# Low halves of tiles 6 and 12 moved from VectorE to GpSimd in a gated cross-attention block

## The chip, the cores and the metric

One core of a Trainium2 chip runs the whole program. The metric is device time in microseconds (us), median of several runs. Engines are named as the profile names them: PE is TensorE's matmul side, PEld its weight loads, ACT is ScalarE, DVE is VectorE, POOL is GpSimd, SP is SyncE, which issues the DMAs.

## The reference, cut to what matters

Input x is 8 rows of 256 tokens by 256 features; the context is 8 rows of 1601 tokens by 256. One layer does gated attention and then a small mixture of experts:

```python
ln_out = _ln(_layernorm(x), ln_w, ln_b)
q, k, v = fp8_linear(ln_out) ...        # 8 groups, 2 heads each, 128 wide; q and k layer-normed per head
core = softmax(q k^T / sqrt(128)) v     # over the 256 tokens themselves
kx, vx = split(cond @ w_kv_x.T)         # over the 1601 context tokens, kx layer-normed
xout = softmax(qx kx^T / sqrt(128)) vx
x = x + tanh(g_xattn) * fp8(concat(core, xout)) @ wproj.T * scale
x = x + tanh(g_ffn) * (shared expert + top-1 of 8 experts)(_layernorm(x))
```

The change is in the attention only. In it the exponentials p = exp(score) are multiplied with v in three fp16 products: p_hi v_hi, p_hi v_lo and p_lo v_hi, where p_hi is p in fp16 and p_lo = p_f - p_hi (p_f being p in float32) the low half that fp16 lost.

## The kernel before

The attention is a sequence of 64 bodies, one for each row b and group g (at = b * 8 + g), called one after another by `plan`. A body walks over NT = 15 tiles of keys: tiles 0 and 1 are the 256 tokens themselves, tiles 2 to 14 the context (the last has 65 rows). For tile k, PE makes `score` (128 keys by 512 queries), ACT takes the exponential twice (L756 writes p_f, L757 writes p_hi), one of DVE (`low`, L979) and POOL (L1136) subtracts to get p_lo, and PE multiplies with the values into `o_ps` (`pv`, L650 to L652, twelve matmuls). Before the change DVE makes p_lo of the even tiles (8 of 15) and POOL that of the odd ones (7 of 15). The buffers p_f, p_hi and p_lo have three slots each (RING = 3), and `exp(k)` waits until `pv(k - 3)` is done.

Beside its own 15 tiles a body does the preparation for the next one and the projections for the one after that, as small jobs hung on the 15 steps by hand:

```python
STEP_JOBS = {0: ["ST0", "ST1"], 1: ["KV6"], 2: ["MS0", "KT0"], 3: ["MX0"], 4: ["KV0"], 5: ["MX4", "SP0"], 6: ["MS1", "KT1"],
             7: ["KV1", "SP1"], 8: ["MX1", "KV2"], 9: ["OT", "MX3"], 10: ["NS"], 11: ["KV3"], 12: ["KV4", "MX6", "MX5"],
             13: ["MX2", "MX7"], 14: ["KV5", "NC"]}
```

Each job takes one of two PSUM slots of `work` in turn: PE fills it, and ACT and DVE, or one of them, empty it; PE may start a job only when the job two places before has been emptied. The jobs that matter here: KV (context tokens to k and v: PE L560; ACT L703 and L704; DVE v_lo L884, which frees the slot, and bn_stats L887), SP (own tokens to q, k, v: PE L547; ACT L695 and L697; DVE v_lo L875, which frees the slot, and bn_stats L878), MX and MS (largest scores: PE L580 or L585; DVE reduces L910 or L915), KT and ST (transposes: PE L573 or L567; ACT L715 or L708; DVE L905 or L895 and L897).

Each engine has its own instruction stream in the order of the steps. At step k PE does `scores(k + 2)`, the jobs of the step, then `pv(k)`. ACT does `exp(k + 1)`, then its part of the jobs. DVE does `low(k + 1)`, then its part of the jobs, then pieces of two chains that turn statistics into mean and 1/sigma with Newton steps (L178 to L184, L162 to L166). The late chain runs whole at step 3, after the reduce of MX0, on 7 columns; POOL's `scale_keys(1)` (L1114) waits for it at step 5. The other chain is spread over steps 8 to 11 (7, 5, 2 and all remaining pieces), interleaved with eight products `bent` (L950). POOL does its p_lo first at each step, then at step 1 and 6 the rounding of the outputs (L1082, L1086), at step 5 `scale_keys(1)`, at step 6 `piece_lo` (L1151, the split of an expert's weights), at step 13 `key_terms` and `scale_keys(0)`.

Bodies differ a little by group: g = 2, 3, 4 and 7 are plain; g = 0 adds the output projection of the row before; g = 1 adds the layer norm of the next row's tokens on DVE; g = 5 adds their rounding on DVE and POOL; g = 6 adds their transposes. g = 5 and 6 add the split of the next row's context. After the 64 bodies the experts' part follows; nothing in it is changed.

Of the kernel before, what the change touches and what calls it, by code (L numbers as in the profile page):

```python
# [36 lines left out]
NT = ST + CT  # L37
# [41 lines left out]
def rows_of(t):  # L79
    return LAST if t == CT - 1 else P  # L80
# [107 lines left out]
def attention_block(nc, a, x1_dram, inv_smooth, slots, w_split):  # L188

    with ExitStack() as ctx:  # L190
# [3 lines left out]
        def sem(name):  # L194
            return ctx.enter_context(nc.semaphore(name))
# [272 lines left out]
        plo_dve = sem("plo_dve")  # L468
        plo_pool = sem("plo_pool")
# [22 lines left out]
        PIECE_HI_STEP, PIECE_LO_STEP = 5, 6  # L492
        CTX_STEPS = {G - 3: (0, 9, 13), G - 2: (1, 4, 6)}
        SCALE_STEPS = {12: (0, 4), 13: (4, 9), 14: (9, 10)}
        DVE_LO = 8
        POOL_LO = NT - DVE_LO

        def released(jobs):

# [21 lines left out]
        class PE(Body):  # L521
# [111 lines left out]
            def pv(self, k):  # L633
                pe, ap, a_ = self.pe, self.ap, self.at
                t = k - ST
                r = P if k < ST else rows_of(t)
                if k == 0:
                    pe.wait_ge(o_free, a_ * 2 + 1)
                if k == ST:
                    pe.wait_ge(o_free, a_ * 2 + 2)  # L640
                if k % 2 == 0:
                    pe.wait_ge(plo_dve, a_ * DVE_LO + (k // 2 + 1))
                else:
                    pe.wait_ge(plo_pool, a_ * POOL_LO + (k // 2 + 1))
                first, final = k in (0, ST), k in (ST - 1, NT - 1)
                for j in range(4):
                    o = o_ps[:, j // 3, (j % 3) * VW:(j % 3) * VW + VW]
                    ph = p_hi[0:r, k % RING, j * P:(j + 1) * P]
                    pl = p_lo[0:r, k % RING, j * P:(j + 1) * P]
                    nc.tensor.matmul(o, ph, v_hi[0:r, ap, k, :], start=first and j in (0, 3), stop=False, skip_group_check=True)  # L650
                    nc.tensor.matmul(o[:, 0:D], ph, v_lo[0:r, ap, k, :], start=False, stop=False, skip_group_check=True)  # L651
                    last = nc.tensor.matmul(o, pl, v_hi[0:r, ap, k, :], start=False, stop=final, skip_group_check=True)  # L652
                last.then_inc(p_free, 1)

            def body(self, b, g, jobs, attend=True, prep=True, proj=True, ot=True, phase_a=False, pj=False):
                self.index(b, g)
                self.ot = self.at
                self.nc_job = jobs.back(1)
                steps = body_jobs(attend, prep, proj, ot, proj and g == G - 2, pj)
                for k, names in enumerate(steps):  # L660
                    if attend and k + LEAD < NT:
                        self.scores(k + LEAD)
                    if prep and k + LEAD >= NT:
                        self.scores(k + LEAD - NT, 1)
                    for name in names:
                        self.job(name, jobs)
                    if attend:
                        self.pv(k)
# [127 lines left out]
        class DVE(Body):  # L796
# [219 lines left out]
            def body(self, b, g, jobs, attend=True, prep=True, proj=True, ot=True, phase_a=False, pj=False):  # L1016
                self.index(b, g)
                self.pj = b - 1
                first = phase_a and not attend
                normed = first or (g == 1 and not (isinstance(b, int) and b == B - 1))  # L1020
                tokens = self.norm_tokens() if normed else iter(())
                steps = body_jobs(attend, prep, proj, ot, proj and g == G - 2, pj)
                if first:
                    for _ in tokens:
                        pass
                    for st in range(ST):
                        self.token_magnitudes(st)
                    for part in range(len(CTX_PARTS)):
                        self.split_ctx(part)
                for k, names in enumerate(steps):  # L1030
                    if k == 0 and attend and ot:
                        if proj and g == G - 2:
                            self.dve.wait_ge(rq_done, (b + 1) * ST + ST)
                        self.round_outputs(self.at - 1)
                    if attend and k % 2 == 1:
                        self.low(k + 1)
                    if prep and k + 1 == NT:
                        self.low(0, 1)
                    if attend and k == ST:
                        if ot:  # L1040
                            self.dve.wait_ge(ro_sum, self.at)
                        self.take_outputs(0, g)
                    for name in names:
                        self.job(name, jobs)
                    if prep and k == LATE_CHAIN_STEP:
                        for _ in self.norms(self.pr, 1):
                            pass
                    if proj:
                        for _ in range(SELF_CHAIN.get(k, 0)):
                            if next(self.chain, "done") == "done":  # L1050
                                break
                    if attend and k >= 5:
                        next(tokens, None)
                    if attend and phase_a and k in MAG_STEPS:
                        self.token_magnitudes(MAG_STEPS.index(k))
                    if attend and proj and g in CTX_STEPS and k == CTX_STEPS[g][2] and (phase_a or g == G - 2):
                        self.split_ctx(CTX_STEPS[g][0])
                if attend:
                    assert next(tokens, None) is None
                    self.take_outputs(1, g)  # L1060
                if first:
                    self.dve.wait_ge(slots_cleared, 16)
# [12 lines left out]
        class Pool(Body):  # L1075
# [48 lines left out]
            def body(self, b, g, jobs, attend=True, prep=True, proj=True, ot=True, phase_a=False, pj=False):  # L1124
                pool = self.pool
                self.index(b, g)
                steps = body_jobs(attend, prep, proj, ot, proj and g == G - 2, pj)
                if phase_a and not attend:
                    for n in range(2 * ST):
                        self.round_tokens(n // 2, n % 2)  # L1130
                for k, names in enumerate(steps):
                    if attend and k % 2 == 0 and k + 1 < NT:
                        m = k + 1
                        r = P if m < ST else rows_of(m - ST)
                        pool.wait_ge(exp_done, self.at * NT + (m + 1 + EXP_CREDIT))
                        nc.gpsimd.tensor_tensor(p_lo[0:r, m % RING, :], p_f[0:r, m % RING, :], p_hi[0:r, m % RING, :],  # L1136
                                                ALU.subtract).then_inc(plo_pool, 1)
                    if prep and k == LATE_NORM_STEP:
                        pool.wait_ge(stat_step, self.pr * STAT_STEPS + STAT_STEPS)
                        self.scale_keys(1)  # L1140
                    if proj and k == KEY_STEP:
                        pool.wait_ge(stat_step, self.pq * STAT_STEPS + STAT_STEPS // 2)
                        self.key_terms()
                        self.scale_keys(0)
                    if attend and ot and k == 1:
                        self.round_sum(yo[:], self.at - 1, ro_mag, ro_sum)
                    if attend and ot and k == 6:
                        self.round_difference(ro[:], self.at - 1, ro_sum, ro_done)
                    if attend and k == PIECE_LO_STEP:
                        pool.wait_ge(piece_hi_done, self.at + 1)  # L1150
                        nc.gpsimd.tensor_tensor(piece_lo[:], piece[:], piece_hi[:], ALU.subtract).then_inc(piece_lo_done, 1)  # L1151
                    if attend and phase_a and k in ROUND_STEPS:
                        for n in ROUND_STEPS[k]:
                            self.round_tokens(n // 2, n % 2)
                    for name in names:
                        jobs.step()
# [749 lines left out]
```

## Time and profile before

| What | Value |
|---|---|
| Median of 3 runs | 3710.53 us (3710.39 to 3721.86) |
| The profiled execution, its own time | 3698.06 us |
| Its span, first to last instruction | 3696.3 us |
| Mean granted TensorE clock | 0.949 of full speed |
| Busiest engines by share of the span | DVE 83%, PE 79% |

The profiled execution is 0.34% shorter than the median of the runs. Busy shares are averages over the setup, the 64 bodies and the experts' part; which engine is waited for has to be read stage by stage.

### The profile page before, as it was taken

The page shows a single profiled execution, that of the slowest core. Times are in us where ns is not written, and L with a number is a line of the kernel's source. Part 1 is how long each engine was busy: PE and PEld are TensorE (multiplying, and loading weights), DVE is VectorE, ACT ScalarE, POOL GpSimd, SP SyncE. Part 2 cuts the span into 40 slices and gives each one's busy share as a digit, 9 for nine tenths or more (in the row PEclk, how much of TensorE's full clock was granted, in tenths as well). Part 3 has the DMA queues.
Part 4 walks back from the last instruction along what each step waited for, and adds up shares of the span by engine and source line. Part 5 has one row for each costly group of instructions (what it writes and reads, how often), then busy time and mean ns, then how long its engine had stood idle before and what let it go on. Part 6 is the DMA issues. An engine that isn't in the chain of part 4 may idle for free. (4 is left out here: it accounts for less than half of the span.)

```text
span 3696.3 us, 81865 instructions
## 1 busy us (share of the span) xinstructions
PE 2926.5 (79%) x27075; PEld 2121.2 (57%) x27075; DVE 3083.6 (83%) x8637; ACT 2114.7 (57%) x4696; POOL 1313.7 (36%) x1445
## 2 busy tenths in 40 slices
PE   0578878787878878787878878787878878888677
PEld 0356656565656656565656656565656656666454
DVE  6689888899979898889979888899979898988523
ACT  0356665566646665566646665566646666666222
POOL 2124343334423343334324433334324343334222
PEclk9899999999989999999989999999989999999898
DMA  5000000000000001000000000000000000000512
GB/s 195 29 9 17 17 26 27 17 17 26 20 24 17 17 26 33 10 17 26 20 24 17 17 26 27 16 17 26 20 24 17 17 26 23 17 12 19 185 58 78
DMA packets 83410, 115.56 MB, mean 31 GB/s; under 512 B 7328, under 2 KB 67616, under 8 KB 82208
## 3 DMA queue, kind: packets, MB, share of 16 engines
q1 hardware_dynamic: 81440, 105.86, 9.1%
q8 instruction: 238, 3.90, 0.4%
q0 software_dynamic: 1536, 4.20, 0.3%
q14 instruction: 196, 1.61, 0.1%
HBM read 83.54 MB, written 26.49 MB: 30 GB/s over the span
## 5 line engine op out<-in xcount | busy, mean ns | idle before, releaser
L1136 POOL TENSOR_TENSOR p_lo<-p_f,p_hi 128x512 f16<-128x512 f32 x448 | 530.2, 1184 | 1684.5 <-ACT p_hi L757 1683.8
L650 PE MATMUL o_ps<-v_hi,p_hi 128*128 128x129 f16 (+1 forms) x3840 | 720.3, 224 | 202.3 <-DVE p_lo L979 155.7
L652 PE MATMUL o_ps<-v_hi,p_lo 128*128 128x129 f16 (+1 forms) x3840 | 719.3, 224 | 0.0
L651 PE MATMUL o_ps<-v_lo,p_hi 128*128 128x128 f16 (+1 forms) x3840 | 717.8, 223 | 0.0
L703 ACT ACTIVATE raw_k<-work 128x256 f32<-128x256 f32 (+1 forms) x448 | 165.0, 368 | 871.8 <-PE work L560 871.3
L756 ACT ACTIVATE p_f<-score 128x512 f32<-128x512 f32 (+1 forms) x960 | 570.8, 595 | 27.8 <-PE score L631 16.5
L757 ACT ACTIVATE p_hi<-score 128x512 f16<-128x512 f32 (+1 forms) x960 | 577.5, 602 | 0.0
L560 PE MATMUL work<-wkv_hi,ctx_hi 128*128 128x256 f16 (+1 forms) x1664 | 480.2, 289 | 122.0 <-DVE selfT_lo L897 71.8
L650 PEld LDWEIGHTS o_ps<-v_hi,p_hi 128*128 128x128 f16 (+1 forms) x3840 | 382.1, 100 | 265.4 <-DVE p_lo L979 166.5
L910 DVE TENSOR_REDUCE mx<-work 128x1 f32<-128x834 f32 x512 | 508.4, 1013 | 6.6 <-DVE xt L831 3.4
L979 DVE TENSOR_TENSOR p_lo<-p_f,p_hi 128x512 f16<-128x512 f32 (+1 forms) x512 | 466.8, 912 | 24.3 <-ACT p_hi L757 13.5
L560 PE MATMUL work<-wkv_lo,ctx_hi 128*128 128x256 f16 (+1 forms) x1664 | 476.6, 286 | 0.0
L560 PE MATMUL work<-wkv_hi,ctx_lo 128*128 128x256 f16 (+1 forms) x1664 | 475.2, 286 | 0.0
L651 PEld LDWEIGHTS o_ps<-v_lo,p_hi 128*128 128x128 f16 (+1 forms) x3840 | 382.4, 100 | 24.9 <-issue 0.3
L652 PEld LDWEIGHTS o_ps<-v_hi,p_lo 128*128 128x128 f16 (+1 forms) x3840 | 382.8, 100 | 0.0
L629 PE MATMUL score<-selfT_hi,kxT_hi 128*128 128x512 f16 (+1 forms) x832 | 327.1, 393 | 26.9 <-issue 16.4
L631 PE MATMUL score<-selfT_hi,kxT_lo 128*128 128x512 f16 (+1 forms) x832 | 327.5, 394 | 0.0
L630 PE MATMUL score<-selfT_lo,kxT_hi 128*128 128x512 f16 (+1 forms) x832 | 327.2, 393 | 0.0
L580 PE MATMUL work<-kxT_hi,selfT_hi 128*128 128x417 f16 x1024 | 267.9, 344 | 74.9 <-DVE v_lo L884 70.5
L560 PEld LDWEIGHTS work<-wkv_hi,ctx_hi 128*128 128x128 f16 (+1 forms) x1664 | 173.3, 104 | 241.8 <-DVE selfT_lo L897 100.5
L884 DVE TENSOR_TENSOR v_lo<-work,v_hi 128x256 f16<-128x256 f32 (+1 forms) x448 | 179.5, 401 | 154.3 <-ACT v_hi L704 144.4
L1114 POOL TENSOR_TENSOR raw_k<-raw_k,rstd 128x762 f32<-128x762 f32 (+1 forms) x128 | 201.0, 1571 | 199.9 <-DVE rstd L166 199.9
(256 smaller groups left out, 6644.2 us busy)
## 6 DMA issues: line engine op xcount, KB each, us to landing
smooth<-inv_smooth SPq DMA_DIRECT2D x64, 256.0 KB, 3.4
piece<-in_w_experts SPq DMA_DIRECT2D x64, 216.0 KB, 3.1
w_split<-piece_hi SPq DMA_DIRECT2D x64, 108.0 KB, 2.7
w_split<-piece_lo SPq DMA_DIRECT2D x64, 108.0 KB, 3.1
ctx_in<-in_ctxT SPq DMA_DIRECT2D x8, 833.0 KB, 4.5
w_stage<-in_w_self SPq DMA_DIRECT2D x8, 768.0 KB, 6.8
ctx_in<-in_ctxT SPq DMA_DIRECT2D x8, 768.0 KB, 4.5
ew_hi<-w_split SPq DMA_DIRECT2D x1, 6048.0 KB, 24.9
```

The lines of the kernel that those rows point to most:

```text
L560: last = nc.tensor.matmul(o, (ctx_hi, ctx_hi, ctx_lo)[part][:, c, t * P:t * P + r], (wkv_hi, wkv_lo, wkv_hi)[part][:, c, bass.ds(wg * 2 * ...
L629: nc.tensor.matmul(o, k_hi, q_hi, start=True, stop=False)
L630: nc.tensor.matmul(o, k_hi, q_lo, start=False, stop=False)
L631: nc.tensor.matmul(o, k_lo, q_hi, start=False, stop=True).then_inc(scores_done, 1)
L650: nc.tensor.matmul(o, ph, v_hi[0:r, ap, k, :], start=first and j in (0, 3), stop=False, skip_group_check=True)
L651: nc.tensor.matmul(o[:, 0:D], ph, v_lo[0:r, ap, k, :], start=False, stop=False, skip_group_check=True)
L652: last = nc.tensor.matmul(o, pl, v_hi[0:r, ap, k, :], start=False, stop=final, skip_group_check=True)
L756: nc.scalar.activation(p_f[0:r, k % RING, :], s, ACT.Exp, scale=SCALE)
L757: nc.scalar.activation(p_hi[0:r, k % RING, :], s, ACT.Exp, scale=SCALE).then_inc(exp_done, 1)
L910: nc.vector.tensor_reduce(mx[:, j % 2, 4 + j // 2:5 + j // 2], spans, AX_XY, ALU.max).then_inc(free, 1)
L979: nc.vector.tensor_tensor(p_lo[0:r, k % RING, :], p_f[0:r, k % RING, :], p_hi[0:r, k % RING, :], ALU.subtract)\
L1136: nc.gpsimd.tensor_tensor(p_lo[0:r, m % RING, :], p_f[0:r, m % RING, :], p_hi[0:r, m % RING, :], ALU.subtract).then_inc(plo_pool, 1)
```

## The change

POOL makes the low halves of tiles 1, 3, 5, 6, 7, 9, 11, 12 and 13 (nine of 15), DVE those of the other six (0, 2, 4, 8, 10 and 14). POOL's subtraction for tile 6 stands at its step 5, ahead of `scale_keys(1)`, that for tile 12 at its step 11. The waits of `pv` count accordingly. No other work is added, removed or moved.

```diff
         SCALE_STEPS = {12: (0, 4), 13: (4, 9), 14: (9, 10)}
-        DVE_LO = 8
-        POOL_LO = NT - DVE_LO
+        POOL_TILES = (1, 3, 5, 6, 7, 9, 11, 12, 13)
+        DVE_TILES = tuple(k for k in range(NT) if k not in POOL_TILES)
...
-                if k % 2 == 0:
-                    pe.wait_ge(plo_dve, a_ * DVE_LO + (k // 2 + 1))
+                if k in DVE_TILES:
+                    pe.wait_ge(plo_dve, a_ * len(DVE_TILES) + (DVE_TILES.index(k) + 1))
                 else:
-                    pe.wait_ge(plo_pool, a_ * POOL_LO + (k // 2 + 1))
+                    pe.wait_ge(plo_pool, a_ * len(POOL_TILES) + (POOL_TILES.index(k) + 1))
...
-                    if attend and k % 2 == 1:
+                    if attend and k + 1 in DVE_TILES:
                         self.low(k + 1)
...
-                    if attend and k % 2 == 0 and k + 1 < NT:
+                    if attend and k + 1 in POOL_TILES:
                         m = k + 1
                         r = P if m < ST else rows_of(m - ST)
                         pool.wait_ge(exp_done, self.at * NT + (m + 1 + EXP_CREDIT))
```

## Rows read from the trace of the kernel before

**Rows 1.** The page's part 1: busy us, share of the span, instructions.

```profile
PE 2926.5 (79%) x27075; PEld 2121.2 (57%) x27075; DVE 3083.6 (83%) x8637; ACT 2114.7 (57%) x4696; POOL 1313.7 (36%) x1445
```

**Rows 2.** Waits, all engines: who waited for whom, us in total, times, longest.

```profile
PE o_ps L650 <- DVE p_lo L979: 155.7, 57, 4.8
...
PE work L547 <- DVE v_lo L884: 85.9, 63, 3.0
...
DVE v_lo L884 <- ACT v_hi L704: 144.4, 196, 3.3
```

**Rows 3.** Timeline of a plain body (g = 4), steps 4 and 5.

```profile
1647.63 0.62 ACT L757 ACTIVATE p_hi<-score 128x512 f16<-128x512 f32 x1
...
1648.43 0.17 DVE L165 SCALAR_TENSOR_TENSOR st_c<-st_c,st_d 128x7 f32<-128x7 f32 x1
...
1648.88 1.67 POOL L1114 TENSOR_TENSOR raw_k<-raw_k,rstd 128x889 f32<-128x889 f32 x1 [2.94 <-DVE rstd L166]
...
1648.95 0.43 DVE L884 TENSOR_TENSOR v_lo<-work,v_hi 128x256 f16<-128x256 f32 x1
...
1649.43 0.28 PE L547 MATMUL work<-w_self,xq_hi 128*128 128x260 f16 x1 [1.18 <-DVE v_lo L884]
...
1649.68 1.41 DVE L979 TENSOR_TENSOR p_lo<-p_f,p_hi 128x512 f16<-128x512 f32 x1
...
1651.02 1.01 DVE L910 TENSOR_REDUCE mx<-work 128x1 f32<-128x834 f32 x1
...
1651.69 0.36 ACT L697 ACTIVATE v_hi<-work,cols 128x128 f16<-128x128 f32 x1
...
1652.08 0.35 DVE L875 SCALAR_TENSOR_TENSOR v_lo<-work,cols,v_hi 128x128 f16<-128x128 f32 x1
```

**Rows 4.** Timeline of the last body of this kind (row 7, g = 5), same step.

```profile
3340.54 0.36 ACT L697 ACTIVATE v_hi<-work,cols 128x128 f16<-128x128 f32 x1
...
3340.94 0.35 DVE L875 SCALAR_TENSOR_TENSOR v_lo<-work,cols,v_hi 128x128 f16<-128x128 f32 x1
```

**Rows 5.** Timeline of the plain body, step 3: POOL's tile 5, DVE's chain.

```profile
1644.78 1.16 POOL L1136 TENSOR_TENSOR p_lo<-p_f,p_hi 128x512 f16<-128x512 f32 x1 [2.71 <-ACT p_hi L757]
...
1645.00 0.96 DVE L178 TENSOR_TENSOR st_a<-stats 128x7 f32<-128x7 f32 x1
```

**Rows 6.** Timeline of the plain body, steps 9 to 11: tiles 10, 11 and 12.

```profile
1663.64 0.60 ACT L757 ACTIVATE p_hi<-score 128x512 f16<-128x512 f32 x1
...
1664.32 1.21 POOL L1136 TENSOR_TENSOR p_lo<-p_f,p_hi 128x512 f16<-128x512 f32 x1 [3.60 <-ACT p_hi L757]
...
1664.35 0.17 DVE L165 SCALAR_TENSOR_TENSOR st_c<-st_c,st_d 128x16 f32<-128x16 f32 x1
1664.55 1.13 DVE L950 SCALAR_TENSOR_TENSOR bent<-raw_self,mean,gain 128x128 f32<-128x128 f32 x1
...
1665.22 0.57 ACT L757 ACTIVATE p_hi<-score 128x512 f16<-128x512 f32 x1
...
1665.61 0.68 DVE L979 TENSOR_TENSOR p_lo<-p_f,p_hi 128x512 f16<-128x512 f32 x1
...
1669.72 0.69 DVE L979 TENSOR_TENSOR p_lo<-p_f,p_hi 128x512 f16<-128x512 f32 x1
...
1671.55 0.42 DVE L884 TENSOR_TENSOR v_lo<-work,v_hi 128x256 f16<-128x256 f32 x1 [1.14 <-ACT v_hi L704]
```

**Rows 7.** Timeline of a body with g = 5, before its tile 10.

```profile
1715.31 0.57 ACT L757 ACTIVATE p_hi<-score 128x512 f16<-128x512 f32 x1
...
1716.15 0.17 DVE L164 TENSOR_TENSOR st_c<-rstd 128x16 f32<-128x16 f32 x1
...
1717.09 0.69 DVE L979 TENSOR_TENSOR p_lo<-p_f,p_hi 128x512 f16<-128x512 f32 x1
```

**Rows 8.** Two plain bodies by window: PE, PEld, DVE, ACT, POOL busy, then PEclk.

```profile
1635.30:1682.80 47.50, 41.17 (x397) 30.09 (x396) 41.97 (x123) 31.12 (x71) 17.92 (x21) 0.96 0.05 17
1788.30:1834.10 45.80, 39.45 (x396) 29.27 (x395) 42.73 (x123) 31.09 (x70) 17.88 (x21) 1.00 0.06 17
```

## The prediction

> **What bounds the kernel now.** I read the page's part 1 first: DVE is the busiest engine (83%) ahead of PE (79%), and POOL is at 36% [rows 1]. That invites moving work from DVE to POOL, but a share says nothing of when. So next the waits of PE: its two largest waits that recur are for DVE, namely `pv(10)` for DVE's p_lo of tile 10 (155.7 us) and SP0 for the v_lo of KV0 (85.9 us in 63 waits, once a body) [rows 2]. Neither is for tile 6 or 12. The third view is the timeline of a plain body, engine by engine, around the two instructions that leave DVE and the two that arrive on POOL. The same offsets, to some 10 ns, recur from body to body, so one body stands for many.
>
> Around tile 6: DVE ends its late Newton chain, does v_lo of KV0 (1648.95), and that releases PE's SP0 at 1649.43 after 1.18 us of idling. SP0 runs, ACT empties it until 1652.05 (1651.69 + 0.36), and DVE takes its own part (L875) at 1652.08, 0.03 us after ACT. In between DVE fills the time with low(6) (1.41 us) and MX4's reduce, which ends at 1652.03 [rows 3]. So the path is chain, v_lo of KV0, SP0 on PE, ACT, L875; low(6) lies beside it, exactly filling the turnaround. The last body with this step shows ACT ending at 3340.90 and L875 at 3340.94 [rows 4]; that 0.03 us holds in all 62 bodies that have the step, but for a few hundredths.
>
> Around tile 12: low(10) at 1665.61 is what `pv(10)` waits for. DVE then goes through the chain, low(12) at 1669.72, and KV3's v_lo at 1671.55, which waited 1.14 us for ACT [rows 6]. Low(12) also lies beside the path.
>
> **What the change removes.** Low(6), 1.41 us, in 62 bodies: worth nothing, since L875 cannot start before ACT's end. The cover is that turnaround; were it gone, it would be worth up to 1.41 us. MX4's slot comes free earlier, but PE is then still busy with SP0 and `pv(5)`. Low(12), 0.69 us: worth nothing where KV3's v_lo waits for ACT. In the plain bodies without that wait, PE's next stop (MX5) is for KV4's v_lo, one of the 196 that wait for ACT (144.4 us) [rows 2]. In the g = 1 bodies DVE is late throughout, and I count 0.2 us of 0.6 us (7 bodies, -1 us), because the norm_bias behind it falls into POOL's tile 13. Bounds for this term: 0 and 7 times 0.6, 4 us.
>
> **What it adds, and to whom.** A POOL p_lo takes 1.16 us [rows 5], far from POOL's limit. But look at what DVE's operations with two SBUF inputs do when they start inside one. L178 on 7 columns takes 0.96 us and ends at 1645.96, 0.02 us after POOL's tile 5 (1644.78 + 1.16); L165, as narrow, takes 0.17 us outside [rows 3, 5]. L950 takes 1.13 us and ends 0.15 us after POOL's tile 11 (1665.53) [rows 6], and low(6) itself takes 1.41 us against low(12)'s 0.69, because it runs into `scale_keys(1)`, which ends at 1650.55 [rows 3]. V_lo, whose other input is in PSUM, shows no such thing: 0.43 us inside `scale_keys(1)`, 0.42 us outside [rows 3, 6]. The trace thus shows DVE's two-input operations waiting out a POOL operation that began before them. L165 began 0.03 us after POOL's record did and was not held [rows 6]; the next one was.
>
> The Trainium skill says the same in "SBUF — State Buffer", section "Who interferes with whom": an instruction of VectorE with two SBUF inputs contends with a GpSimd instruction that reads SBUF, and whichever comes first keeps the shared ports until it is done. By that rule alone the hold here would run from L165's start to POOL's end, 1.06 us a body and 66 us in all; by the rows, where the held operation ends only 0.02 us behind POOL, it is 0.91 us.
>
> Tile 6, step by step. Its p_hi ends at 1648.25; POOL is idle then (its tile 5 ended at 1645.94 [rows 5]) and starts 0.08 us later, as it does for tile 11 (1664.24 to 1664.32 [rows 6]): at 1648.33, to end at 1649.49. DVE's L165 stands at 1648.43, 0.10 us behind, with L166 and v_lo of KV0 after it [rows 3]. Held, L165 ends at 1649.51 instead of 1648.60: +0.91 us. It pushes v_lo of KV0, hence SP0, ACT and L875, hence everything behind; `scale_keys(1)` moves with the chain and KT1 behind it as well. 62 bodies by 0.91 us are +56 us. Lower bound: L165 slips through and L166 is held, about 0.75 us, 47 us. Upper: all of 1.06 us, 66 us. The point from which it would be nothing: POOL done before 1648.43, which needs exp(6) more than a microsecond earlier.
>
> Tile 12. Its p_hi ends at 1665.79, so POOL wants to start at 1665.87, 0.26 us after low(10) began [rows 6]. Low(10) has the ports and ends at 1666.29; POOL then runs to about 1667.45 while DVE is in MX3's reduce, 1.01 us long like MX4's [rows 3] and from PSUM, until some 1667.2. The next chain step may be held 0.2 us, away from the path: 0. In the 7 bodies with g = 5 DVE is later: p_hi ends at 1715.88, POOL would start at 1715.96 and hold L164 (1716.15) until 1717.14, so that low(10), at 1717.09 now, comes 0.8 us later [rows 7]. `pv(10)` waits for it: 7 by 0.82 is +6 us. If it fell before low(10) in every body, it would be 62 by up to 1.1, +68 us; if nowhere, 0. I take the 7.
>
> **The clock.** PE now idles 2.1 us before `pv(10)`. In 21 of the 31 plain bodies the granted clock is then at its lower level (1.2 GHz) for a few us, in 10 not; such a body lasts 47.5 us at a mean clock of 0.96 against 45.8 us at 1.00 [rows 8], 1.7 us. As every body gets longer, where such a stretch falls shifts. I count an even split, 5 fewer, -8 us; none at all would be -36, all of them +17. SP0's wait grows from 1.18 to 2.1 us and could bring such stretches of its own; bound 0 to 20 bodies by 1.5, +30 us.
>
> **Sum.** +56 +6 -1 -8 = +53 us. Against the profiled execution, 3698 us, that is 3751; the median of the runs is 12.5 us above it, so I forecast 3763 us, 1.4% slower.
>
> **Rivals.** (a) The freed DVE time counts: DVE is busiest, so 62 bodies by 1.41 + 0.69 give -130 us, 3580. It would need L875 to be waiting for DVE; against it stands 0.03 us behind ACT in every body, first to last [rows 3, 4]. A milder form on the same side is that POOL's tile 6 does not hold the chain, and fewer low clock stretches remain (all 21 gone, 36 us): 3675. It decides as soon as the hold is under about 0.4 us a body, which speaks against [rows 5]. 0.08. (b) The move does nothing: both lows lie beside the path and the 7-column steps slip past POOL. 3711, within 0.3%. For it: L165 was not held once [rows 6]. Against: L178, same size, was. 0.10. (c) Tile 12 gets in ahead of low(10) in most bodies. It misses by 0.26 us now, and the margin is fixed by ACT's order behind KV2, not by anything moved. +53 + 55 by 0.8 = 3807. 0.07. (d) SP0's longer wait brings low clock in a third of the bodies: +30, 3793. 0.10. Main case 0.65, own range 3740 to 3780.
>
> **Chances.** About 0.3% (11 us) is what a measurement can tell from no change. Faster 0.08, same 0.10, slower 0.82. The range that leaves out no more than 2 in 10 goes from 3722 to 3810: it drops (a) and (b), 0.18.
>
> **What the profile after would show.** DVE L979 384 times, POOL L1136 576 times. In a plain body one of the last L165 or L166 before KV0's v_lo takes about 1.1 us instead of 0.17; PE's wait of L547 for v_lo goes from 85.9 to about 140 us; DVE idles 1.3 us before L875; L164 in g = 5 takes a microsecond. DVE's L979 falls by 134 us and the time does not. If L165 and L166 stay at 0.17, step tile 6 is wrong. If the wait of L547 grows but the time doesn't, some later slack that I did not see takes it up; the wait of `pv(10)`, which I hold to be unchanged, is where it would show.

## The result and the profile after

The changed kernel takes 3760.59 us (median of 3 runs, 3755.23 to 3765.75) against 3710.53 before: ratio 1.0125, interval 1.0088 to 1.0161, 50 us slower. The forecast was 3763. The profiled execution took 3755.23 us with a span of 3753.5, 57.2 more than the profiled one before.

The page's part 1 of the kernel after answers to [rows 1]: busy us, share of the span, instructions.

```profile
PE 2929.2 (78%) x27075; PEld 2146.2 (57%) x27075; DVE 2996.9 (80%) x8509; ACT 2113.2 (56%) x4696; POOL 1471.9 (39%) x1573
```

DVE has 128 instructions fewer, POOL 128 more. Span less PE's busy time is 824.3 us after and 769.8 before: PE idles 54.5 us longer, nearly the whole loss. Part 5 of the same page has the two groups of subtractions (line, engine, operation, count | busy us, mean ns of one | idle before, and its releaser):

```profile
L1136 POOL TENSOR_TENSOR p_lo<-p_f,p_hi 128x512 f16<-128x512 f32 x576 | 693.2, 1204 | 1749.3 <-ACT p_hi L757 1748.0
...
L979 DVE TENSOR_TENSOR p_lo<-p_f,p_hi 128x512 f16<-128x512 f32 (+1 forms) x384 | 329.4, 858 | 17.2 <-ACT p_hi L757 12.7
```

The waits of [rows 2] and two others in the kernel after (us in total, times, longest):

```profile
DVE v_lo L884 <- ACT v_hi L704: 176.7, 224, 3.3
...
PE o_ps L650 <- DVE p_lo L979: 166.4, 57, 5.7
...
DVE v_lo L875 <- ACT v_hi L697: 163.8, 121, 2.7
...
PE work L547 <- DVE v_lo L884: 144.8, 63, 4.0
...
PE work L580 <- DVE v_lo L884: 61.6, 69, 1.6
```

The same view of the kernel before has these two beside those of [rows 2]:

```profile
PE work L580 <- DVE v_lo L884: 70.5, 70, 1.6
...
DVE v_lo L875 <- ACT v_hi L697: 42.3, 61, 2.2
```

SP0's wait grew by 58.9 us, `pv(10)`'s by 10.7. L580's has shrunk by 8.9, and DVE now waits for ACT at L875 in the turnaround that low(6) used to fill.

The timeline of the same plain body (g = 4), steps 4 and 5, against [rows 3] (start, duration, instruction, idle before it and its releaser):

```profile
1665.53 0.62 ACT L757 ACTIVATE p_hi<-score 128x512 f16<-128x512 f32 x1
...
1666.22 1.15 POOL L1136 TENSOR_TENSOR p_lo<-p_f,p_hi 128x512 f16<-128x512 f32 x1 [2.39 <-ACT p_hi L757]
...
1666.33 1.06 DVE L165 SCALAR_TENSOR_TENSOR st_c<-st_c,st_d 128x7 f32<-128x7 f32 x1
...
1667.67 1.67 POOL L1114 TENSOR_TENSOR raw_k<-raw_k,rstd 128x889 f32<-128x889 f32 x1 [0.30 <-DVE rstd L166]
...
1667.74 0.42 DVE L884 TENSOR_TENSOR v_lo<-work,v_hi 128x256 f16<-128x256 f32 x1
...
1668.23 0.28 PE L547 MATMUL work<-w_self,xq_hi 128*128 128x260 f16 x1 [2.08 <-DVE v_lo L884]
...
1670.48 0.36 ACT L697 ACTIVATE v_hi<-work,cols 128x128 f16<-128x128 f32 x1
...
1670.88 0.35 DVE L875 SCALAR_TENSOR_TENSOR v_lo<-work,cols,v_hi 128x128 f16<-128x128 f32 x1 [1.39 <-ACT v_hi L697]
```

POOL's subtraction ends at 1667.37, L165, which began 0.11 us behind it, at 1667.39. From ACT's L757 to SP0 it is now 2.70 us; in [rows 3] it was 1.80. PE's idle time before SP0 is 2.08 instead of 1.18. In 48 of the 62 bodies it is this L165 that is held. In seven bodies with g = 6 it is an earlier L166 (the wait goes from 2.99 us, in two of them 2.87, to 3.95), and in seven with g = 0 an L164 that began 0.01 us behind POOL (from 1.18 to 2.28).

Steps 9 to 11 of this body, against [rows 6]:

```profile
1683.12 1.15 POOL L1136 TENSOR_TENSOR p_lo<-p_f,p_hi 128x512 f16<-128x512 f32 x1 [3.61 <-ACT p_hi L757]
...
1683.14 1.16 DVE L165 SCALAR_TENSOR_TENSOR st_c<-st_c,st_d 128x16 f32<-128x16 f32 x1
...
1684.60 0.68 DVE L979 TENSOR_TENSOR p_lo<-p_f,p_hi 128x512 f16<-128x512 f32 x1
...
1684.65 1.65 POOL L1136 TENSOR_TENSOR p_lo<-p_f,p_hi 128x512 f16<-128x512 f32 x1 [0.39 <-ACT p_hi L757]
...
1685.34 0.29 PE L650 MATMUL o_ps<-v_hi,p_hi 128*128 128x129 f16 x1 [2.35 <-DVE p_lo L979]
```

Here low(10) begins first, and it is POOL's tile 12 that is stretched: 1.65 us instead of 1.16. But L165, 0.02 us behind POOL's tile 11, was held this time; in [rows 6], 0.03 us behind, it was not, and the next operation was. `pv(10)` waits 2.35 us, not 2.13.

Two stretches of the body with g = 5, against [rows 7], the first of them DVE's, the second PE's; and PE's in the kernel before:

```profile
1735.94 1.12 DVE L164 TENSOR_TENSOR st_c<-rstd 128x16 f32<-128x16 f32 x1
...
1737.84 0.68 DVE L979 TENSOR_TENSOR p_lo<-p_f,p_hi 128x512 f16<-128x512 f32 x1
...
1738.58 0.29 PE L650 MATMUL o_ps<-v_hi,p_hi 128*128 128x129 f16 x1 [5.73 <-DVE p_lo L979]
```

```profile
1717.83 0.29 PE L650 MATMUL o_ps<-v_hi,p_hi 128*128 128x129 f16 x1 [4.77 <-DVE p_lo L979]
```

The predicted hold of L164 is there, and the wait is 0.96 us longer. The hold isn't confined to operations with two inputs either. In a body with g = 6:

```profile
1361.59 2.13 POOL L1086 TENSOR_TENSOR ro<-q_sum,q_mag 128x1024 bf16<-128x1024 f32 x1
...
1361.62 2.12 DVE L919 TENSOR_SCALAR mx_neg<-mx 128x4 bf16<-128x4 f32 x1
```

L919 has one tensor as input and 4 columns. It ends 0.02 us behind POOL; outside of POOL's operations it takes 0.17 us.

Two plain bodies after by window (columns as in [rows 8]):

```profile
1653.50:1702.00 48.50, 41.06 (x396) 30.33 (x395) 41.07 (x121) 31.09 (x71) 20.64 (x23) 0.96 0.05 16
2077.60:2124.30 46.70, 39.47 (x397) 29.38 (x395) 40.85 (x121) 31.07 (x71) 20.47 (x23) 1.00 0.06 17
```

At full clock a plain body went from 45.8 to 46.7 us, 0.9 more, which is the hold; the body in which the clock fell to 1.2 GHz for a while from 47.5 to 48.5.

### The profile page after: what moved, and what is told of

The parts are those of the page before. It is cut to its first block and busy times, and to the rows that moved or that the text cites. A ratio compares the mean times of both kernels' runs of the same rounds, so it can differ in the third digit from the quotient of the medians.

```text
span 3753.5 us, 81865 instructions
## 1 busy us (share of the span) xinstructions
PE 2929.2 (78%) x27075; PEld 2146.2 (57%) x27075; DVE 2996.9 (80%) x8509; ACT 2113.2 (56%) x4696; POOL 1471.9 (39%) x1573
## 5 line engine op out<-in xcount | busy, mean ns | idle before, releaser
L1136 POOL TENSOR_TENSOR p_lo<-p_f,p_hi 128x512 f16<-128x512 f32 x576 | 693.2, 1204 | 1749.3 <-ACT p_hi L757 1748.0
L650 PE MATMUL o_ps<-v_hi,p_hi 128*128 128x129 f16 (+1 forms) x3840 | 733.7, 227 | 210.5 <-DVE p_lo L979 166.4
L652 PE MATMUL o_ps<-v_hi,p_lo 128*128 128x129 f16 (+1 forms) x3840 | 731.3, 226 | 0.0
L651 PE MATMUL o_ps<-v_lo,p_hi 128*128 128x128 f16 (+1 forms) x3840 | 730.4, 225 | 0.0
L757 ACT ACTIVATE p_hi<-score 128x512 f16<-128x512 f32 (+1 forms) x960 | 578.0, 602 | 0.0
L560 PE MATMUL work<-wkv_hi,ctx_hi 128*128 128x256 f16 (+1 forms) x1664 | 469.8, 282 | 120.9 <-DVE selfT_lo L897 72.3
L560 PE MATMUL work<-wkv_lo,ctx_hi 128*128 128x256 f16 (+1 forms) x1664 | 467.0, 281 | 0.0
L560 PE MATMUL work<-wkv_hi,ctx_lo 128*128 128x256 f16 (+1 forms) x1664 | 465.9, 280 | 0.0
L979 DVE TENSOR_TENSOR p_lo<-p_f,p_hi 128x512 f16<-128x512 f32 (+1 forms) x384 | 329.4, 858 | 17.2 <-ACT p_hi L757 12.7
L547 PE MATMUL work<-w_self,xq_hi 128*128 128x260 f16 (+1 forms) x1024 | 218.6, 274 | 145.5 <-DVE v_lo L884 144.8
L580 PE MATMUL work<-kxT_hi,selfT_hi 128*128 128x417 f16 x1024 | 266.9, 343 | 66.0 <-DVE v_lo L884 61.6
```

Of the source, the lines that this page charges most:

```text
L560: last = nc.tensor.matmul(o, (ctx_hi, ctx_hi, ctx_lo)[part][:, c, t * P:t * P + r], (wkv_hi, wkv_lo, wkv_hi)[part][:, c, bass.ds(wg * 2 * ...
L757: nc.scalar.activation(p_hi[0:r, k % RING, :], s, ACT.Exp, scale=SCALE).then_inc(exp_done, 1)
L979: nc.vector.tensor_tensor(p_lo[0:r, k % RING, :], p_f[0:r, k % RING, :], p_hi[0:r, k % RING, :], ALU.subtract)\
```

## The experiments

The theory: POOL's subtraction at tile 6 holds the late chain by 0.9 us a body, whatever its data are for. The rivals: the missing low(6) or low(12) matters itself; POOL's load matters; tile 12 does it. Each kernel was timed in five rounds beside the kernel before on the same chip. The ratio and its interval are to that kernel and come from all the runs; they can differ a little from the quotient of the two medians. The kernels came in three groups. The kernel before had a median of 3727.45 us beside tile 6 alone, tile 12 alone, low(6) on one column and the extra subtraction; 3716.02 beside tile 6 behind `scale_keys(1)`, the extra memset and the first two with tile 11 on DVE; 3721.18 beside the whole change again, the memset with a small low(6) and the two that move tile 5.

**Each tile alone**, and then the whole change once more.

```diff
+        POOL_TILES = (1, 3, 5, 6, 7, 9, 11, 13)          # tile 6 alone
+        POOL_TILES = (1, 3, 5, 7, 9, 11, 12, 13)         # tile 12 alone
+        POOL_TILES = (1, 3, 5, 6, 7, 9, 11, 12, 13)      # the whole change
```

> Only tile 6 moves to GpSimd. Theory (hold): the move holds VectorE's late Newton chain once a body, SP0 on TensorE then starts 0.90 us later in each of 62 bodies, so about +50 us (+1.3%), most of the change's +50 us; the wait of L547 for v_lo about 143 us as after the whole change. Rival (tile 12 is the costly one, by getting ahead of tile 10's low half): this kernel within 10 us of before.

> Only tile 12 moves to GpSimd. Theory (hold): the low half of tile 10 is held only in the 7 bodies with g = 5, 7 by 0.97 us, and by 0.2 us here and there, so 0 to +10 us; the wait of L547 for v_lo stays at 86 us. Rival (tile 12 is the costly one): +40 us or more. Rival (VectorE's freed 0.69 us counts): -20 us or more.

> The whole change once more, beside the kernel before on the chip of this call, since the kernel before alone differed by 0.5% between two chips. Theory: what the change adds is fixed in the program (SP0's wait 0.90 us longer in 62 bodies, tile 10's low half later in the g = 5 bodies), what the clock adds is not; the ratio lies between the 1.008 of tile 6 alone and the 1.0125 of the first measurement. Rival (the clock makes most of the loss): a ratio below 1.004 on some chip.

Tile 6 alone: 3762.34 us, 1.0083 [1.0070, 1.0097]. Tile 12 alone: 3731.1, 1.0009 [1.0000, 1.0018]. Both: 3759.01, 1.0097 [1.0077, 1.0117]. Tile 6 is most of the loss; tile 12 is at the edge of what can be told. Tile 6 alone costs 35 us by the medians, less than the 50 expected, though SP0's wait came out as expected (142.6 us, 143 forecast). Waits of tile 6 alone, then of tile 12 alone:

```profile
PE o_ps L650 <- DVE p_lo L979: 158.3, 57, 4.8
...
PE work L547 <- DVE v_lo L884: 142.6, 63, 4.0
```

```profile
PE o_ps L650 <- DVE p_lo L979: 176.0, 57, 5.7
...
PE work L547 <- DVE v_lo L884: 86.5, 63, 3.0
```

SP0's wait comes with tile 6, `pv(10)`'s with tile 12. But the parts don't simply add: with tile 12 alone `pv(10)`'s wait grows by 20.3 us, more than with both tiles. The excess is in seven bodies with g = 2, where it is 3.41 us instead of 2.13. One of them:

```profile
1582.74 1.15 DVE L165 SCALAR_TENSOR_TENSOR st_c<-st_c,st_d 128x16 f32<-128x16 f32 x1
...
1584.25 1.15 POOL L1136 TENSOR_TENSOR p_lo<-p_f,p_hi 128x512 f16<-128x512 f32 x1 [0.39 <-ACT p_hi L757]
1584.38 1.57 DVE L979 TENSOR_TENSOR p_lo<-p_f,p_hi 128x512 f16<-128x512 f32 x1
...
1586.01 0.29 PE L650 MATMUL o_ps<-v_hi,p_hi 128*128 128x129 f16 x1 [3.41 <-DVE p_lo L979]
```

L165, which started just behind POOL's tile 11 (1582.71), was held, so low(10) came later, and POOL's tile 12 got in 0.13 us ahead of it: low(10) takes 1.57 us instead of 0.68. This was not expected in a body of this kind. PE's idle time in total grows by only 5.4 us, as other waits shrink (L580's by 12.9).

**Is the removed work worth anything?** The kernel before, with DVE's low(6) on one column instead of 512; the other columns of tile 6's low half are left out of the computation.

```diff
-                nc.vector.tensor_tensor(p_lo[0:r, k % RING, :], ...
+                n = 1 if k == 6 else Q
+                nc.vector.tensor_tensor(p_lo[0:r, k % RING, 0:n], ...
```

> The division of tiles is that of before, but VectorE's low half of tile 6 is cut to one column of 512 (the product with that tile's low half is left wrong): VectorE gets some 1.2 us a body for nothing, and GpSimd gets no more work. Theory: this time lies beside the path, under SP0's way through TensorE and ScalarE, so within 10 us of before (3711). Rival (VectorE's time is the bound): 62 bodies by 1.2 us, -75 us (-2%).

3727.01 us, 0.9997 [0.9988, 1.0006]. The timeline of the same body (low(6) is one line further down):

```profile
1655.25 0.89 DVE L980 TENSOR_TENSOR p_lo<-p_f,p_hi 128x1 f16<-128x1 f32 x1
...
1657.65 0.35 DVE L875 SCALAR_TENSOR_TENSOR v_lo<-work,cols,v_hi 128x128 f16<-128x128 f32 x1 [0.58 <-ACT v_hi L697]
```

The edit frees less than was expected. Low(6) still reads two inputs inside `scale_keys(1)`, which holds it, so that one column takes 0.89 us instead of 1.41. That is 0.5 us a body and not 1.2, 32 us in all if it counted, well outside the interval: DVE waits for ACT instead. The whole of low(6) is off DVE in the run with the later place below, which isn't clearly faster either. For low(6), rival (a) is out. No run takes low(12) away by itself.

**POOL's instruction by itself.** The kernel before, with a subtraction of the same shape on constants into a buffer that nobody reads, where the change puts tile 6.

```diff
+                    if attend and k + 1 == 6:
+                        pool.wait_ge(exp_done, self.at * NT + (6 + 1 + EXP_CREDIT))
+                        nc.gpsimd.tensor_tensor(extra[:], ..., ..., ALU.subtract)
                     if prep and k == LATE_NORM_STEP:
```

> The division of tiles is that of before, VectorE still makes tile 6's low half, but GpSimd does a subtraction of the same shape on constant data, into a buffer that nobody reads, at the place and behind the wait that tile 6 has in the change. Theory (hold): the same loss as tile 6 alone, about +50 us, though nobody waits for this subtraction. Rival (the loss comes from TensorE or from the ring of three buffers waiting for a low half that GpSimd makes later): within 10 us of before.

3763.71 us, 1.0093 [1.0079, 1.0107], with DVE still making all its tiles. The timeline of the same body (lines one further down):

```profile
1674.30 1.15 POOL L1141 TENSOR_TENSOR extra<-inv_scale,w_proj 128x512 f16<-128x512 f32 x1 [2.39 <-ACT p_hi L758]
...
1674.40 1.07 DVE L165 SCALAR_TENSOR_TENSOR st_c<-st_c,st_d 128x7 f32<-128x7 f32 x1
...
1676.30 0.40 PE L548 MATMUL work<-w_self,xq_hi 128*128 128x260 f16 x1 [2.08 <-DVE v_lo L885]
```

It reproduces the hold and the loss of tile 6 alone (36 us by the medians) with none of the change's dataflow. What costs is an instruction of POOL at that moment; which kind of instruction, the memset below tells.

**The same tile, another place.** Tile 6 on POOL, but behind `scale_keys(1)`; tile 12 on DVE.

```diff
+                    if prep and k == LATE_NORM_STEP:
+                        pool.wait_ge(stat_step, ...)
+                        self.scale_keys(1)
                     if attend and k + 1 in POOL_TILES:
...
-                        self.scale_keys(1)
```

> Tile 6 moves to GpSimd as in the change, tile 12 stays on VectorE, but GpSimd makes tile 6's low half behind scale_keys(1) instead of ahead of it, when VectorE's late chain is over. GpSimd has as much work as with tile 6 alone. Theory (hold): nothing of the path is held, within 10 us of before. Rival (GpSimd's load, or a low half of tile 6 made off VectorE, costs by itself): +40 us or more, as the low half is now even later.

3716.59 us, 0.9986 [0.9969, 1.0002]. The timeline of that body:

```profile
1656.36 0.17 DVE L165 SCALAR_TENSOR_TENSOR st_c<-st_c,st_d 128x7 f32<-128x7 f32 x1
...
1657.35 0.28 PE L547 MATMUL work<-w_self,xq_hi 128*128 128x260 f16 x1 [1.18 <-DVE v_lo L884]
...
1658.47 1.16 POOL L1139 TENSOR_TENSOR p_lo<-p_f,p_hi 128x512 f16<-128x512 f32 x1
```

The same move with the same load on POOL costs nothing once it stands 2 us later. POOL's load is out: the place decides.

**An instruction of POOL that only writes.** The kernel before, with a memset of 1152 columns at that place, behind a subtraction of one column.

```diff
+                        nc.gpsimd.tensor_tensor(one[:], ..., ..., ALU.subtract)
+                        nc.gpsimd.memset(extra[:], 0.0)
```

> As the extra subtraction, but the extra work of GpSimd is a subtraction of one column and then a memset of 1152 float32 columns, about 1 us, which reads nothing. If what holds VectorE is GpSimd's reading (as the Trainium skill's page SBUF — State Buffer has it under Who interferes with whom), the chain is not held beyond 0.2 us: within 12 us of before. If any GpSimd instruction in flight holds two-input operations of VectorE: +35 us or more. Either way the start of scale_keys(1) is not moved by more than the chain is.

3743.54 us, 1.0072 [1.0056, 1.0087]: the expected time was missed. The timeline shows why (lines two further down):

```profile
1658.74 0.17 DVE L165 SCALAR_TENSOR_TENSOR st_c<-st_c,st_d 128x7 f32<-128x7 f32 x1
...
1658.76 1.06 POOL L1143 MEMSET extra<- 128x1152 f32 x1
...
1658.94 0.17 DVE L166 SCALAR_TENSOR_TENSOR rstd<-st_c,rstd 128x7 f32<-128x7 f32 x1
...
1659.77 1.67 POOL L1116 TENSOR_TENSOR raw_k<-raw_k,rstd 128x889 f32<-128x889 f32 x1
...
1659.98 2.00 DVE L981 TENSOR_TENSOR p_lo<-p_f,p_hi 128x512 f16<-128x512 f32 x1
...
1661.99 0.36 ACT L699 ACTIVATE v_hi<-work,cols 128x128 f16<-128x128 f32 x1
...
1662.85 0.33 DVE L877 SCALAR_TENSOR_TENSOR v_lo<-work,cols,v_hi 128x128 f16<-128x128 f32 x1
```

The memset did not hold the chain: L166 runs in 0.17 us inside it, here as in 61 other bodies, and SP0's wait is 87.3 us in total. The Trainium skill ("SBUF — State Buffer", "Who interferes with whom") has it so, that a VectorE instruction with two SBUF inputs contends with a GpSimd instruction that reads SBUF, not with one that only writes it; this run agrees. But the memset kept POOL from `scale_keys(1)`, which now starts 0.52 us behind the v_lo of KV0 and not 0.07 ahead of it [rows 3]. Low(6), held by it until its end, takes 2.00 us instead of 1.41, and the v_lo of SP0 comes 0.50 us behind ACT instead of 0.03: the cover that hid low(6) had no slack left. If that is all, the loss goes away when low(6) is small. So the same kernel with low(6) on one column (the rest of that tile's low half left out):

> The extra memset of before, and VectorE's low half of tile 6 cut to one column. The memset cost 27 us though it held no step of the late chain and SP0 waited no longer: it started scale_keys(1) 0.5 us later, which held VectorE's low half of tile 6 for 2.0 us instead of 1.41, and that had only 0.03 us to spare. Theory: with tile 6's low half cut to one column nothing is left to be pushed, within 8 us of before. Rival (later keys for KT1, or the memset itself, cost the time): still +20 us or more.

3724.96 us, 1.0010 [0.9997, 1.0023]. The loss is gone, and in the way the theory has it: low(6) on one column is still held but takes 1.47 us, 0.53 less, and in the plain bodies the v_lo of SP0 is back to 0.03 us behind ACT.

**The hold that is in the kernel already: POOL's tile 11.** If POOL's reads hold `pv(10)`'s chain in the kernel before [rows 6], then moving work the other way, to DVE, should gain. First tile 11 on DVE, then also tile 12 on POOL.

```diff
+        POOL_TILES = (1, 3, 5, 7, 9, 13)                 # tile 11 on DVE
+        POOL_TILES = (1, 3, 5, 7, 9, 12, 13)             # and tile 12 on POOL
```

> The other way round: GpSimd keeps only tiles 1, 3, 5, 7, 9 and 13, VectorE makes nine low halves, tile 11's among them. GpSimd's tile 11 now holds a step of VectorE's chain (1.13 us instead of 0.35) just ahead of tile 10's low half, for which TensorE waits 2.13 us. Theory (hold): without it tile 10's low half comes 0.78 us earlier in 55 to 62 bodies, -40 to -50 us, and with TensorE's wait down to 1.4 us the stretches at the lower clock behind it go too, up to another -36 us: 3625 to 3670. VectorE pays 0.69 us for tile 11 beside the path. Rival (VectorE's load is the bound): +0.69 by 62, +43 us.

> As the last one, but GpSimd takes tile 12: its tiles are 1, 3, 5, 7, 9, 12 and 13. Theory (hold): tile 10's low half starts at about 1664.8 in the plain body's time and tile 12's exponential ends at 1665.8, so GpSimd cannot get ahead of it there; the same gain as with tile 11 on VectorE, within 15 us of it. Rival: tile 12 on GpSimd holds the chain pieces behind tile 10 and gives back 0.5 us a body, 30 us worse than the last one.

3667.49 us, 0.9866 [0.9848, 0.9884], and 3682.25, 0.9907 [0.9892, 0.9922]. Giving DVE more work makes it faster by 1.3%. With tile 11 gone, tile 12 on POOL costs 15 us, at the edge of what was expected, and in the way of the rival: in the plain body it holds an L166 behind low(10) for 0.5 us (0.68 instead of 0.17), and `pv(11)` waits 1.44 us instead of 0.91. In the bodies with g = 5 it gets in ahead of low(10) as well, and `pv(10)` waits 4.78 instead of 3.82. Of the first of the two the wait, then PE's row at `pv(10)` of the same body, then that body's window:

```profile
PE o_ps L650 <- DVE p_lo L979: 152.7, 104, 3.8
```

```profile
1649.07 0.23 PE L650 MATMUL o_ps<-v_hi,p_hi 128*128 128x129 f16 x1 [1.35 <-DVE p_lo L979]
```

```profile
1619.10:1665.40 46.30, 39.83 (x399) 29.40 (x398) 42.12 (x124) 31.25 (x72) 16.92 (x20) 1.00 0.05 17
```

`pv(10)` waits 1.35 us instead of 2.13, but `pv(11)` now waits as well (104 waits instead of 57), and the total has hardly moved. At full clock this body is even longer than before, 46.3 us against 45.8 [rows 8]. So the first half of what was expected, 40 to 50 us from the hold, did not come: PE's idle time as a whole is 776.7 us against 769.8. The gain is the clock, whose mean went to 0.962. None of the 31 plain bodies has a stretch at 1.2 GHz any more; before, 21 had one.

**A better place for tiles 5 and 6.** Tile 5 on POOL holds the first operation of the late chain (L178, [rows 5]). DVE makes it instead, behind its part of KV0; tile 11 stays on DVE. Then tile 6 on POOL behind `scale_keys(1)` as well.

```diff
+        POOL_TILES = (1, 3, 7, 9, 13)                    # or (1, 3, 6, 7, 9, 13)
-                    if attend and k + 1 in DVE_TILES:
+                    if attend and k + 1 in DVE_TILES and k + 1 != 5:
                         self.low(k + 1)
...
+                    if attend and k + 1 == 5:             # behind the jobs of the step
+                        self.low(5)
```

> Built on tile 11 on VectorE, which was 1.3% faster than before. Tile 5 moves to VectorE too, done behind its part of KV0 instead of at the head of step 4; GpSimd keeps 1, 3, 7, 9 and 13. GpSimd's tile 5 now holds L178 at the head of the late chain for 0.77 us (0.96 instead of 0.19). Theory: v_lo of KV0 comes 0.77 us earlier in 62 bodies, -48 us, but VectorE then has two low halves in SP0's turnaround where it has 0.03 us to spare, which gives back the 0.69 us of tile 5 there, so about the time of tile 11 alone (ratio 0.984 to 0.990). Rival (VectorE's load is not the limit there at all): ratio about 0.975.

> As the last one, and tile 6 on GpSimd behind scale_keys(1), where it cost nothing, so that VectorE has one low half in SP0's turnaround as before. Theory (hold): both gains stand, tile 11's (-48 us) and tile 5's (-48 us), ratio 0.972 to 0.978, the best of all. Rival (the gain at step 4 is eaten by a later slack, or GpSimd is late with tile 7 behind tile 6): ratio 0.985 or more.

3642.92 us, 0.9785 [0.9766, 0.9805], and 3628.9, 0.9750 [0.9731, 0.9768], 92 us faster than the kernel before beside it and the best here. The timeline of the second, same body:

```profile
1611.51 0.16 DVE L178 TENSOR_TENSOR st_a<-stats 128x7 f32<-128x7 f32 x1
...
1615.14 0.28 PE L547 MATMUL work<-w_self,xq_hi 128*128 128x260 f16 x1 [0.38 <-DVE v_lo L884]
```

L178 takes 0.16 us instead of 0.96, and SP0's wait falls by the same 0.80, from 1.18 to 0.38. A hold taken out of the chain comes back to the hundredth. Against tile 11 on DVE alone, PE's idle time falls by 44.1 us at nearly the same clock, close to the 48 expected. The first of the two missed its range of 0.984 to 0.990: the second low half makes L875 start 0.51 us behind ACT, so it gave back 0.48 us and not 0.69. The rest of that difference wasn't traced.

## Why the prediction was right in size

**What the loss consists of.** From the page and the core's span of each profiled execution. Rest is the span less PE's busy time; the last column is 2 x (1 - clock) x span, the time that the granted clock stood at its lower level of 1.2 GHz, good to about 4 us for the rounding of the clock.

| Kernel | Span | PE busy | Rest | Clock | At 1.2 GHz |
|---|---|---|---|---|---|
| before | 3696.3 | 2926.5 | 769.8 | 0.949 | 377 |
| after | 3753.5 | 2929.2 | 824.3 | 0.948 | 390 |
| the whole change again | 3761.9 | 2933.3 | 828.6 | 0.945 | 414 |
| tile 6 alone | 3760.6 | 2939.9 | 820.7 | 0.944 | 421 |
| tile 12 alone | 3731.7 | 2956.5 | 775.2 | 0.940 | 448 |
| low(6) on one column | 3715.3 | 2942.4 | 772.9 | 0.946 | 401 |
| extra subtraction | 3760.1 | 2939.9 | 820.2 | 0.944 | 421 |
| tile 6 behind `scale_keys(1)` | 3720.8 | 2948.8 | 772.0 | 0.945 | 409 |
| tile 11 on DVE | 3667.2 | 2890.5 | 776.7 | 0.962 | 279 |
| tiles 5 and 6 moved | 3627.8 | 2895.2 | 732.6 | 0.960 | 290 |

**The hold of tile 6: right.** Forecast +56 us from 62 bodies by 0.91; SP0's wait grew by 58.9 (forecast about 140 in total, 144.8 read), in the plain body by 0.90. L165 was the one held there, as the margin of 0.10 us said; that in 14 bodies it was another operation changed the sum little. The extra subtraction and the later place show it to be the hold and nothing else of the move.

**The removal worth nothing: right for low(6)**, by low(6) on one column, by the run that moves it off DVE at no loss or gain, and by the 1.39 us or more that DVE now idles ahead of L875 (forecast 1.3). For low(12) it isn't shown. L979 fell from 466.8 to 329.4 us, by 137.4 (forecast 134). DVE's busy time fell by only 86.7 [rows 1], mostly because some 60 held steps now count about 0.9 us more each as "busy".

**Tile 12: right in g = 5, `pv(10)` not unchanged elsewhere.** In g = 5 the 7 bodies cost 0.96 us each (forecast 0.82), 6.7 us together. But I held that wait to be unchanged elsewhere, and it grew by 10.7 us in all. The rest is 0.8 us in the first body with g = 0, about 0.2 in each g = 1 body, where I had counted a gain of 1 us in all, and the near tie of L165 with POOL's tile 11: 2.35 us instead of 2.13 in 12 of the ordinary bodies, against 3 before. The step that fails is the margin. I took the 0.26 us between low(10) and tile 12 as fixed by ACT's order, but the near tie moves low(10), to 0.05 us ahead of tile 12 in the body shown and to 0.13 behind it with tile 12 alone.

**The clock: mis-sized, even its sign.** The term was -8 us, from an even split of the stretches at the lower level. The time at that level went from about 377 to 390 us, which at half speed is +6, good to some 3 us. Of the 31 plain bodies 19 have such a stretch instead of 21 (16 forecast), and the other bodies have more of it than before.

**The sum: near, in part by luck.** It came to +53, and the profiled executions differ by 57.2. Put the measured sizes into the same terms and add what was left out: 58.9 for SP0, 10.7 for `pv(10)`, 6 for the clock, less 8.9 at L580, give 67. The other 10 us are small waits that shrank (6 us together) and PE's busy time, which grew by 2.7 and not 6. L580's 8.9 us come from bodies with g = 5 and 6. In g = 6 DVE's split of the context (L1013) mostly takes 1.9 to 2.3 us now and not 2.96, since it meets POOL's operations otherwise; that this is what frees L580 there was read, not tested. And when the whole change was measured again, it cost 38 us and not 50. The forecast of the time was closer than its terms deserve.

**What isn't settled.** In the later runs the whole difference was 35 us (tile 6 alone) and 38 us (the whole change again), while PE's rest stood at 820.7, 48 us above that of the kernels with an unheld chain (772.0 and 772.9). The PE of tile 6 behind `scale_keys(1)` is busy for 2948.8 us at a clock of 0.945, that of tile 6 alone for 2939.9 at 0.944: about 10 us of the hold come back inside PE's busy time. Which matmuls run closer together wasn't tested. And why the kernel with tile 11 on DVE has no stretch at 1.2 GHz in its plain bodies was read, not tested: the one long wait of PE (2.13 us) had become two shorter ones (1.35 and 0.91).

**The rivals.** (a) is out for low(6), and the kernel got slower. (b) holds nearly for tile 12 and for the removal of low(6), not for tile 6. (c) did not happen in most bodies: with the change, tile 12 starts ahead of low(10) in 15 of 64, those with g = 1 and 5 and one with g = 0. But it was nearer than its margin said, as the g = 2 bodies of tile 12 alone show. (d) is out for SP0: its wait of 2.08 us brought no extra 30 us of lower clock; the body at full clock that is shown has that wait too.

## What to carry to other kernels

Before an elementwise operation with SBUF inputs goes from DVE to POOL, price it by whom it will hold: place its start and end beside DVE's operations that read SBUF, those with two inputs above all, and see which of them leads to PE's next wait. Here DVE was relieved of 137 us of subtractions and the kernel lost 50 us, and the move of tile 6 was free 2 us later. Moving tiles 5 and 11 the other way, from POOL to DVE, gained 2.1%, of which the 1.3% of tile 11 came by the clock. Count small operations at the head and the tail of a dependent chain first: they are the ones that turn 0.17 us into 1.1.

## What the runs showed of the hardware

- A start within 0.02 or 0.03 us of POOL's goes either way: at 0.03 L165 was not held [rows 6], at 0.02 in the kernel after it was (1.16 us). Of 47 such starts of L165 in the kernel before, 40 were not held and 7 were. At 0.10 to 0.12 us behind, the L165 of the late chain was held all 48 times in the kernel after.
- A held narrow operation ends 0.02 or 0.03 us behind POOL's. One-input TENSOR_SCALAR operations are held too: beside L919 (2.12 us), L181 on 16 columns takes 2.00 us behind POOL's L1086 in seven bodies.
- The memset on POOL held none of the two-input operations that began inside it (L166, 0.17 us in 62 bodies). DVE's v_lo, which has one input in PSUM, was not held inside `scale_keys(1)` (0.43 us).
- The hold goes both ways: POOL's tile 12, which started 0.05 us behind DVE's low(10), took 1.65 us instead of 1.16.
- The kernel before had medians of 3710.5, 3727.5, 3716.0 and 3721.2 us in four groups of runs, up to 0.5% apart, the last two on the same chip; its single executions had clocks of 0.942 to 0.949. A smaller difference can only be told with both kernels side by side on one chip.
